# Message, one and codes in front of the edge's features, and bucket loads of half a record

### What does this kernel compute?

```python
h = relu(layernorm(x));  x = x + segment_sum(edge_weight[:, None] * h[dst], src, N) @ weight + bias
h = relu(layernorm(x));  x = x + (1 + eps) * h + segment_sum(relu(h[src] + edge_attr_48), dst, N)
h = relu(layernorm(x));  x = x + two rounds of the degree-normalised sum over src of h[dst]
h = relu(layernorm(x));  x = x + the degree-normalised sum over dst of h[src]
```

### What was edited?

In a record, the message, the one and the two codes now come first (51 floats), and the edge's features behind them (48). The first stage's load takes the first 51 floats of each record; the second stage's takes the last 49, of which the first is the second code. The two tiles shrink to match. All readers and writers of a record take the new columns.

```diff
-        brec = pha("brec", [128, 5, GB, RB], F32)
+        brec = pha("brec", [128, 5, GB, RB - D], F32)
...
-        assert stq.off <= pha.off
-        top = Placer(nc, pha.off)
+        top = Placer(nc, max(pha.off, stq.off))
...
-        erec = phb("erec", [128, 5, GB, RB], F32)
+        erec = phb("erec", [128, 5, GB, D + 1], F32)
...
-                p.tensor_tensor(rm[:, o, :, :], brec[:, r, :, D:2 * D], brec_u[:, r, :, D:2 * D, 1],
+                p.tensor_tensor(rm[:, o, :, :], brec[:, r, :, 0:D], brec_u[:, r, :, 0:D, 1],
...
-                v.tensor_tensor(rec[:, s, h * 10:h * 10 + 10, D:2 * D],
+                v.tensor_tensor(rec[:, s, h * 10:h * 10 + 10, 0:D],
...
-                                    erec[:, r, :, 0:D], ALU.add).then_inc(m_ad, 1)
+                                    erec[:, r, :, 1:D + 1], ALU.add).then_inc(m_ad, 1)
...
-                    a.copy(dm5[:, r, :, :], erec[:, r, :, 98:99].to_broadcast([128, GB, 2])).then_inc(m_dm, 1)
+                    a.copy(dm5[:, r, :, :], erec[:, r, :, 0:1].to_broadcast([128, GB, 2])).then_inc(m_dm, 1)
...
-                    sp.dma_start(rec[:, s, :, 0:D], rowsE[:, bass.ds((K - 1) * CT + (5 + s * SB), SB), :]).then_inc(l_ea[s], 16)
+                    sp.dma_start(rec[:, s, :, D + 3:RB], rowsE[:, bass.ds((K - 1) * CT + (5 + s * SB), SB), :]).then_inc(l_ea[s], 16)
...
-                sp.dma_start(brec[:, g % 5, 0:nb, :], recB[bass.ds(K, 1), :, g * GB:g * GB + nb, :]
+                sp.dma_start(brec[:, g % 5, 0:nb, :], recB[bass.ds(K, 1), :, g * GB:g * GB + nb, 0:D + 3]
...
-                    sp.dma_start(erec[:, r, 0:nb, :], recB[bass.ds(K, 1), :, g * GB:g * GB + nb, :]
+                    sp.dma_start(erec[:, r, 0:nb, :], recB[bass.ds(K, 1), :, g * GB:g * GB + nb, D + 2:RB]
```

More of the change, by code:

```diff
@@ L1506, in _ @@
             ch(v.memset(zt[:, :, :], 0.0))
-            ch.put(v.memset(zt[:, :, 97:99], -1.0))
+            ch.put(v.memset(zt[:, :, D + 1:D + 3], -1.0))
             ch.put(v.tensor_scalar(qidb[:, :], qiof[:, :], qp[:, :], None, ALU.is_equal))
@@ L1651, in codes_ready @@
                 ends(wN)
-                ch.put(v.memset(rec[:, :, :, 96], 1.0))
-                ch.put(v.memset(rec[:, :, :, 97:RB], 0.0))
+                ch.put(v.memset(rec[:, :, :, D], 1.0))
+                ch.put(v.memset(rec[:, :, :, D + 1:D + 3], 0.0))
                 ch.put(v.tensor_scalar(nowhere[:, :], qiof[:, 0:CT], qno[:, :], None, ALU.add))
@@ L1779, in columns @@
                     return
-                v.tensor_tensor(rm[:, o, :, :], brec[:, r, :, D:2 * D], brec_u[:, r, :, D:2 * D, 1],
+                v.tensor_tensor(rm[:, o, :, :], brec[:, r, :, 0:D], brec_u[:, r, :, 0:D, 1],
                                 ALU.subtract).then_inc(e_r1, 1)
@@ L2214, in sums @@
                     p0 = b * (D + 1)
-                    t.matmul(B8[4 + o][:, p0:p0 + D + 1], soh[:, o, b, :], brec_u[:, r, b, D:2 * D + 1, 1],
+                    t.matmul(B8[4 + o][:, p0:p0 + D + 1], soh[:, o, b, :], brec_u[:, r, b, 0:D + 1, 1],
                              start=True, stop=False, skip_group_check=True)
@@ L2545, in meta @@
                 slot_free(a, K, s)
-                a.copy(rec[:, s, :, 97], srcl[:, bass.ds(ncol(K, s), SB)])
-                a.copy(rec[:, s, :, 98], dlK[:, bass.ds(ncol(K, s), SB)]).then_inc(e_me, 1)
+                a.copy(rec[:, s, :, D + 1], srcl[:, bass.ds(ncol(K, s), SB)])
+                a.copy(rec[:, s, :, D + 2], dlK[:, bass.ds(ncol(K, s), SB)]).then_inc(e_me, 1)
             def make_dT(K, s, h):
@@ L2566, in places @@
                 a.copy(smd[:, r, :, :, :],
-                       brec[:, r, :, 97:99].unsqueeze(3).to_broadcast([128, GB, 2, 2])).then_inc(e_sm, 1)
+                       brec[:, r, :, D + 1:D + 3].unsqueeze(3).to_broadcast([128, GB, 2, 2])).then_inc(e_sm, 1)
             def bucket(K, g, known):
@@ L2829, in load_ea @@
                 if isinstance(K, int) and K == 0:
-                    sp.dma_start(rec[:, s, 15:SB, 0:D], rowsE[:, 0:5, :]).then_inc(l_ea[s], 16)
+                    sp.dma_start(rec[:, s, 15:SB, D + 3:RB], rowsE[:, 0:5, :]).then_inc(l_ea[s], 16)
                 else:
-                    sp.dma_start(rec[:, s, :, 0:D], rowsE[:, bass.ds((K - 1) * CT + (5 + s * SB), SB), :]).then_inc(l_ea[s], 16)
+                    sp.dma_start(rec[:, s, :, D + 3:RB], rowsE[:, bass.ds((K - 1) * CT + (5 + s * SB), SB), :]).then_inc(l_ea[s], 16)
             def load_bucket(K, g):
```

### What did one profiled run look like?

One profiled execution on the slowest core, in us unless ns is written; L12 is line 12 of the kernel. 1 busy time (PEld: TensorE's weight loads), 2 busy tenths in 40 slices (PEclk: granted clock), 3 DMA queues, 4 the chain that ended last, 5 costly groups with the idle time before them and its releaser, 6 DMA issues.

```text
span 8670.3 us, 239228 instructions
## 1 busy us (share of the span) xinstructions
PE 6342.1 (73%) x98024; PEld 5410.4 (62%) x98025; DVE 5145.1 (59%) x7428; ACT 3592.5 (41%) x6626; POOL 4920.3 (57%) x4228
## 2 busy tenths in 40 slices
PE   5666656656655666666656665699999899999999
PEld 4444444444444444444444444588888899999999
DVE  5655555656655555555555565899999610112665
ACT  3544444444544444444444444588888400000000
POOL 2677777777777777777777776688888300000000
PEclk5766767776766677667766677799999999999999
DMA  6766666666666666666666666599999988888998
GB/s 169 213 199 200 198 194 191 205 197 199 203 198 191 189 190 201 198 190 207 196 188 199 188 206 190 183 318 318 316 315 317 292 267 263 282 279 282 277 266 212
DMA packets 1540125, 1968.87 MB, mean 227 GB/s; under 512 B 620045, under 2 KB 1204095, under 8 KB 1538767
## 3 DMA queue, kind: packets, MB, share of 16 engines
q1 hardware_dynamic: 1064800, 1272.38, 49.3%
q10 hardware_dynamic: 374342, 523.47, 19.2%
q0 software_dynamic: 100000, 158.60, 5.8%
HBM read 1335.36 MB, written 618.65 MB: 225 GB/s over the span
## 4 chain that ended last, share of the span: by engine, by line
PE 43%; issue 18%; DVE 17%; another core or an unknown queue 11%; ACT 6%; DMA 1%; POOL 1%; ACTq 1%; SPq 1%; DVEq 0%; POOLq 0%
PE pG L2350 9%; PE pG L2377 7%; PE pT L2233 5%; DVE doh L1727 5%; ACT stg L2588 3%; PE pT L2350 3%; PE pG L2189 2%; PE pG L2233 2%; PE pR L2350 2%; DVE msum L1939 2%; DVE val L1735 2%; PE pG L2200 2%; PE pT L2237 2%; DVE rm L1780 2%
## 5 line engine op out<-in xcount | busy, mean ns | idle before, releaser
L1425 POOL DMA_INDIRECT recB<-rec,qpos x3125 | 3823.7, 1224 | 1631.3 <-issue 835.3
L2233 PE MATMUL pT<-soh,doh 128*128 128x128 bf16 x7064 | 1192.5, 266 | 515.7 <-issue 309.9
L2588 ACT CAST stg<-pT 128x512 fp8e4<-128x512 f32 x1766 | 1000.3, 589 | 1200.7 <-remote 583.3
L2233 PEld LDWEIGHTS pT<-soh,doh 128*128 128x128 bf16 x7064 | 688.8, 117 | 688.3 <-issue 386.5
L1735 DVE TENSOR_REDUCE val<-pG 128x5 f32<-128x490 f32 x628 | 416.0, 662 | 1011.5 <-remote 461.1
L1727 DVE TENSOR_TENSOR doh<-dm,pG 128x2560 bf16<-128x2560 bf16 x530 | 795.1, 1500 | 1.2 <-ACT dm L2674 1.1
L1727 DVE TENSOR_TENSOR doh<-smd,ioc 128x2560 bf16<-128x2560 bf16 x530 | 792.3, 1495 | 0.0
L2314 PE MATMUL pG<-mpl,doh 128*128 128x144 bf16 x10388 | 763.5, 226 | 33.4 <-POOL mpl L1476 24.8
L2233 PE MATMUL pG<-soh,doh 128*128 128x128 bf16 x3536 | 598.9, 266 | 250.5 <-issue 166.3
L2588 ACT CAST stg<-pG 128x512 fp8e4<-128x512 f32 x884 | 521.4, 590 | 599.4 <-remote 292.3
L2314 PEld LDWEIGHTS pG<-mpl,doh 128*128 128x128 bf16 x10388 | 665.8, 96 | 62.5 <-POOL mpl L1476 50.0
(11 more groups left out here) (268 smaller groups left out, 15861.6 us busy)
## 6 DMA issues: line engine op xcount, KB each, us to landing
recB<-zt ACTq DMA_DIRECT2D x102, 2425.5 KB
brec<-recB SPq DMA_DIRECT2D x477, 495.0 KB
erec<-recB SPq DMA_DIRECT2D x477, 495.0 KB, 5.4
cl<-cA SPq DMA_DIRECT2D x80, 2560.0 KB, 10.9
cA<-stg ACTq DMA_DIRECT2D x530, 320.0 KB
cl<-cA SPq DMA_DIRECT2D x40, 2720.0 KB, 11.3
drow<-dlD SPq DMA_DIRECT2D x157, 640.0 KB
srowB<-srD SPq DMA_DIRECT2D x265, 320.0 KB, 5.7
```

The source lines that it names most:

```text
L1425: p.indirect_dma_start(recF, bass.IndirectOffsetOnAxis(ap=qpos[:, s, c:c + 1], axis=0), rec[:, s, c, :], None).then_inc(s_sc[s], 16)
L2233: ins = t.matmul(bank[:, h * 256 + b * 128:h * 256 + b * 128 + 128], doh[:, o, 2 * e + b, h * 128:(h + 1) * 128], soh[:, o, 2 * e + b, :], ...
L2588: a.copy(stg[:, o, :, e * 256:(e + 1) * 256], product_bank(c, e)[:, :].rearrange("p (h x) -> p h x", h=2), saturate=False).then_inc(e_cv, 1)
```

### How long did it take before?

| | |
|---|---|
| time, median of 3 runs | 8,494.75 us (8,465.94 to 8,498.01) |
| span of the profiled execution (its own time; no other is listed for it) | 8,670.3 us |
| busy: PE, DVE, POOL, ACT | 73%, 59%, 57%, 41% |
| moved by DMA | 1,968.87 MB in 1,540,125 packets |
| packets under 512 bytes | 620,045 |

### Faster or slower?

Change in run time: +0.21%.

| | before | after |
|---|---|---|
| time, median of 16 runs each | 8,498.2 us | 8,509.53 us (8,498.07 to 8,522.65) |
| ratio, 95% interval | | 1.0021 (1.0014 to 1.0028) |
| span of the profiled execution (its own time after: 8,498.07 us) | 8,670.3 us | 8,495.8 us |
| moved by DMA | 1,968.87 MB | 1,708.24 MB |
| packets, of them under 512 bytes | 1,540,125; 620,045 | 2,734,108; 1,949,709 |

The kernel moves 261 MB less and is slower by 0.2%. The two medians are 11.3 us apart, 0.13%; the ratio with its interval, 0.21%, is 18 us. The profiled execution of before was longer than its timed ones, so the kernel before was profiled a second time (first experiment, span 8,503.3 us), and stage by stage that trace is compared. In the experiments a ratio is to the kernel before as timed beside that run: its median was 8,489.91 us in the first four and, on another chip, 8,514.83 us in the last two.

The account below looks back on a forecast made before the run. The prediction took no engine as full in the first stage and VectorE as bounding the second, with DMA overtaking it after the change. 8,495 us plus 90 (80 second stage, 10 first) gave 8,585 us, range 8,440 to 8,850.

Parts of the forecast that it names:

- VectorE bounds the second stage, DMA close behind: Second stage before the change: VectorE busy 299.19 of 300 us, DMA share 0.97.
- Ten pieces in place of a block: Loads of brec and erec: one 3,960-byte block per partition becomes ten pieces of 204 or 196 bytes.
- A piece costs 22 ns, so a load 1.76 us against 1.54: Each halved load: 1,280 pieces at 22 ns over 16 engines, 0.22 us more than 128 blocks at 192 ns.
- DMA overtakes VectorE by 0.15 us a step, 80 us over 530 steps: Second stage: DMA's 2.30 us a step becomes 2.52 us, against a step of 2.37 us; 80 us in all.
- 10 us in the first stage: First stage: 117 us more of transfer lie mostly under a queue with room, so 10 us are counted.
- POOL, the busiest, works 1,088 of 1,500 us: First stage, to about 5,600 us: no engine is full, and the DMA share is 0.66.
- The other side: Pieces side by side in SBUF at 16 ns, load 1.28 us, first stage some 80 us shorter; faster by over 0.5%: 0.2.

Follow-up runs that it names:

- first experiment: The kernel before, unchanged, run again for a second profile: 8,505.49 us in one run, span 8,503.3 us.
- the first four: Kernel before unchanged, 8,505.49 us; only the load of brec halved, 8,500.47 us; only that of erec, 8,505.45 us; the change with erec in 396-byte pieces, 8,707.33 us.
- the last two: Kernel after the change with 8-byte pieces of erec, 8,502.46 us, ratio 0.9984; and with 157 memsets on GpSimd, 8,717.64 us, ratio 1.0243.

### Why was the prediction wrong?

The main cause: the loads that were halved did not pace either stage before the change, and their halves cost the DMA engines nearly as much as the whole. The first stage (the scatters of the records and the first layer's sum) is paced by GpSimd's scatters, which the change leaves alone: with 227.7 us of memsets added to GpSimd there, the kernel took 2.2% or some 188 us more than with the change alone. The second stage (the second layer's sum) is paced by VectorE, which after the change is still busy 792.57 of 800 us. What can be located of the loss of 0.21% are 5 to 13 us in the second stage, where loads now and then come late.

- **"VectorE bounds the second stage, DMA close behind": right for the kernel before.** After the change VectorE is busy nearly all the time, but the sync engine's queue, which issues the loads, has become nearly as slow: 28% of the chain of work that ended last are its issues there, and before none was among the chain's main lines.
- **"Ten pieces in place of a block": right.** Packets under 512 bytes rose from 620,045 to 1,949,709.
- **"A piece costs 22 ns, so a load 1.76 us against 1.54": this is the step that failed.** A piece of 196 bytes takes 17.7 ns and a load, 1,280 of them over 16 engines, 1.42 us. With the count held and the bytes changed, 8 bytes took 10.8 ns and 396 bytes 26.5 ns: some 10 ns and then about 25 bytes per ns. The 21.5 ns were what remained in a mixed queue after everything else had been taken out, in a stretch of an execution that was 2% longer than the timed ones; the same remainder in a second profile of the kernel before is 15.5 ns. A remainder carries the errors of all it was taken from. A price that does not go by bytes alone is also what the Trainium skill states ("DMA: Bandwidth & Descriptors", section "Why small descriptors are slow (HBM only)"): a fixed overhead for each packet, and a fixed amount of descriptor data for each operation. The 10.8 ns for 8 bytes agree with there being a fixed part; its size was not compared.
- **"DMA overtakes VectorE by 0.15 us a step, 80 us over 530 steps": it followed from that price and fell with it.** In the same 800 us the DMA share went down, 0.96 to 0.93, and the second stage grew by 13 us (5 in the trace of the run with memsets, whose loads are the same). The overtaking does come with larger pieces: with whole records in single pieces of 396 bytes the share was 1.06 and the kernel took 8,707 us, ratio 1.0257.
- **"10 us in the first stage": the traces show no such growth, but for another reason than room in a queue.** "POOL, the busiest, works 1,088 of 1,500 us" was read as an engine with room. In that longer execution it did wait, up to 8.4 us at a time. In the second profile of the kernel before, 1,500 us hold 1,221.0 us of scatters and 279 us of gaps, each at most 0.3 us: full. The waits of other engines for loads, 1,474 us of ScalarE for `car`, loads of 1.2 KB, among them, are time in which GpSimd works. Nor did the transfers of that stage grow by much: the queue's share was 29.0% before and 29.4% after.
- **The other side, "16 ns a piece, 8,415 us":** that price was close to the measured one, and yet the 80 us did not come, because the first stage does not wait for its loads.

That the kernel came out slower, as forecast, is in part luck: 90 us were forecast by way of DMA engines busier than VectorE, and the 11 to 18 us came while the DMA engines were less busy than before.

What the sum left out is how the microseconds in the second stage arise. With the half load of `erec` (the second stage's tile) alone that stage took 1,272.7 us, with that of `brec` (the first stage's) alone 1,258.1, before 1,260.1 and with both 1,273.1. VectorE's wait for `erec`'s codes went from 1.0 to 13.1 us. Behind a load in pieces, the sync queue's next issue takes 0.92 us instead of 0.33, and the queue's slack (its waits for a buffer to come free) shrinks from 270 us in 800 to 13. In a run whose loads took only two floats of each record, so that the second layer's sum left out the edges' features, the issue took 0.44 us, the slack was 218 us and VectorE waited for nothing. So it is not the count of pieces alone, nor lack of transfer time on average, that makes loads late.

Open: what inside the queue holds the next issue, at a lower DMA share than before; and the rest of the ratio. 0.21% is 18 us, of which 5 to 13 are located; behind the last sum the traces differ by 4 us (1,855.2 us before, 1,859.4 after). Single traces of the first stage differ by up to 40 us between kernels that all scatter alike, and the half load of `brec` alone measured 1.0017 (1.0007 to 1.0027) with no longer stage to show for it. It is also open what stretches the scatters: after the change they took 0.96 us each while VectorE was idle and 1.95 us on average while it worked, so GpSimd's pace in the first stage may not be its own alone.

### What carries over to other kernels?

Before halving a transfer, ask whether anything waits for it: here an engine whose only idle time was a constant 0.3 us before each instruction was full, though its busy share was 81%. Cutting one block into ten pieces with half the bytes saved 8% of its transfer time, not 50%, and cost the issuing queue its lead. A price taken as a remainder of a mixed window deserves a second profile, or one experiment that changes a single size.

### What was not expected of the hardware?

- The scatter's mean time, the same instruction on the same data, was 1,328 to 1,341 ns from kernel to kernel among the traces that were not disturbed; over 3,125 scatters that is 41 us, and the first stages of the six kernels that leave GpSimd's work as it is ended within 40 us of one another, in the order of GpSimd's times: 5,354.7 us with 1,328 ns, 5,394.4 us with 1,341 ns.
- A scatter takes 0.95 to 0.96 us whenever VectorE is idle (166 of 166 in 600 us of the first stage after the change) and up to 5.84 us while it works. That VectorE's work is the cause was not tested.
- A DMA queue can fall behind while its engines are less busy than before (share 0.93 against 0.96): its own issues were held, up to 2.9 us.
